# An index past the table for the empty places of the gathered chunks, and a bound on the gathers

### What is the reference?

```python
# p_ij = clip(0.000244141 * w_i * w_j, 0, 1), w_i ~ (1 + i)^-0.5 with mean 1; adj = (uniform < p_ij)
h = jnp.maximum(_layernorm(x), 0.0)
Wh = h @ W
e = leaky_relu((Wh @ a1)[:, None] + (Wh @ a2)[None, :], 0.2)
x = x + elu(softmax(where(adj > 0, e, -9e15), axis=1) @ Wh)
h = jnp.maximum(_layernorm(x), 0.0)
e = leaky_relu(h @ a[:64] + (h @ a[64:]).T, 0.2)
x = x + relu(softmax(where(adj > 0, e, -9e15), axis=1) @ h)
```

### What was edited?

Before, a place's bit share was max(exponent - 127 x 512, 0), and the index the sum of the two values. Now the share is (exponent - (127 + 16) x 512) x valid, which is the old share less 8192 for an edge and 0 for none; the index is the sum plus 8192, so an edge has the same index as before and an empty place has 8192, one past the table. This takes one more operation for each tile, and the reduction and the addition are in two steps with a semaphore between. Every gather has a bound of 8191 and leaves out indices above it. The row buffers are cleared once by GpSimd ahead of its first sums, as empty places now keep what the buffer holds.

```diff
+        number = sb("number", [P, C0])
...
+        numbered, cleared = sem("numbers_made"), sem("rows_cleared")
...
                     G.indirect_dma_start(
                         chunk_rows(L, cur, c), None, table_d[L.n],
-                        bass.IndirectOffsetOnAxis(ap=col(index_all, cur.chunk + c), axis=0)
-                    ).then_inc(L.rows_in[cur.slot], 16)
+                        bass.IndirectOffsetOnAxis(ap=col(index_all, cur.chunk + c), axis=0),
+                        bounds_check=N - 1, oob_is_err=False).then_inc(L.rows_in[cur.slot], 16)
...
                     G.indirect_dma_start(
                         chunk_rows(L, s.tile, c), None, table_d[L.n],
-                        bass.IndirectOffsetOnAxis(ap=col(index_all, s.tile.chunk + c), axis=0)
-                    ).then_inc(L.rows_in[s.slot], 16)
+                        bass.IndirectOffsetOnAxis(ap=col(index_all, s.tile.chunk + c), axis=0),
+                        bounds_check=N - 1, oob_is_err=False).then_inc(L.rows_in[s.slot], 16)
...
             make_consts()
+            for r in range(ROWS):
+                G.memset(rows[r][:, :], 0.0).then_inc(cleared, 1)
+            pool.wait_ge(cleared, ROWS)
             sum_columns(first_table)
...
-                c.inc(V.tensor_scalar(triples[:, :, 1], exponent[:, 0:n], 127.0 * WORDS, 0.0, ALU.subtract, ALU.max))
+                c.inc(V.scalar_tensor_tensor(out=triples[:, :, 1], in0=exponent[:, 0:n], scalar=(127.0 + BITS) * WORDS,
+                                             in1=valid[:, 0:n], op0=ALU.subtract, op1=ALU.mult))
...
-                with nc.allow_low_precision(reason="whole numbers below 8192"):
-                    V.tensor_reduce(col(index_all, t.chunk, n), e[:, :, 0:2], AX.X, ALU.add).then_inc(indexed, 1)
-                yield
+                if t.p:
+                    dve.wait_ge(indexed, t.p)
+                V.tensor_reduce(number[:, 0:n], e[:, :, 0:2], AX.X, ALU.add).then_inc(numbered, 1)
                 V.tensor_copy(col(target_all, t.chunk, n), e[:, :, 2]).then_inc(targeted, 1)
+                yield
+                dve.wait_ge(numbered, t.p + 1)
+                V.tensor_scalar(col(index_all, t.chunk, n), number[:, 0:n], float(N), None, ALU.add).then_inc(indexed, 1)
                 yield
```

More of the change, by code:

```diff
@@ L1095, in index_of @@
                 e = edges_at(t, 0, n).rearrange("p (c v) -> p c v", v=3)
-                with nc.allow_low_precision(reason="whole numbers below 8192"):
-                    V.tensor_reduce(col(index_all, t.chunk, n), e[:, :, 0:2], AX.X, ALU.add).then_inc(indexed, 1)
+                if t.p:
+                    dve.wait_ge(indexed, t.p)
+                V.tensor_reduce(number[:, 0:n], e[:, :, 0:2], AX.X, ALU.add).then_inc(numbered, 1)
+                V.tensor_copy(col(target_all, t.chunk, n), e[:, :, 2]).then_inc(targeted, 1)
                 yield
-                V.tensor_copy(col(target_all, t.chunk, n), e[:, :, 2]).then_inc(targeted, 1)
+                dve.wait_ge(numbered, t.p + 1)
+                V.tensor_scalar(col(index_all, t.chunk, n), number[:, 0:n], float(N), None, ALU.add).then_inc(indexed, 1)
                 yield
```

### What did one profiled run look like?

How to read it: one execution, slowest core, us unless ns; L and a number is a source line. 1 busy time by engine, 2 the same in 40 slices (tenths; PEclk the granted TensorE clock), 3 DMA queues, 4 the chain that set the end, 5 groups by cost and what they waited for, 6 DMA issues and landing times.

```text
span 1056.5 us, 20820 instructions
## 1 busy us (share of the span) xinstructions
PE 735.2 (70%) x6156; PEld 505.6 (48%) x6221; DVE 658.7 (62%) x3962; ACT 703.2 (67%) x931; POOL 451.7 (43%) x608
## 2 busy tenths in 40 slices
PE   0666776977777776667776767676765268787785
PEld 0445564754444433334443444443444167677675
DVE  7783544465666666766666666666677742567665
ACT  4463547387788989888878888888854224455453
POOL 1033752023432343234324422432256477777772
PEclk9976888798887899998889898988875557967776
DMA  9775958499999999999999999999900121222221
GB/s 344 296 297 198 342 184 331 198 340 357 391 387 391 413 422 417 422 417 412 385 420 411 410 422 422 398 409 405 375 26 17 24 32 29 33 43 38 43 43 30
DMA packets 40501, 289.78 MB, mean 274 GB/s; under 512 B 12896, under 2 KB 18400, under 8 KB 23744
## 3 DMA queue, kind: packets, MB, share of 16 engines
q1 hardware_dynamic: 28512, 274.92, 63.8%
q0 software_dynamic: 10688, 11.31, 6.7%
q10 hardware_dynamic: 1184, 2.16, 0.6%
HBM read 281.93 MB, written 6.42 MB: 273 GB/s over the span
## 4 chain that ended last, share of the span: by engine, by line
PE 23%; DVE 21%; POOL 16%; issue 14%; DMA 4%; DVEq 1%; ACT 1%; POOLq 0%; ACTq 0%
POOL adj L638 14%; PE packed L1584 14%; DMA adj<-in_adj 3%; DVE found L1024 2%; PE starts_ps L1608 2%; PE edges_ps L1608 2%; PE sum_ps L1653 2%; PE s_ps L1628 2%; DVE ranked L1063 1%; DVE dots L1261 1%; DVE place L1120 1%; DVE lower L1047 1%; DVE probsT L1180 1%; DVE bits L1053 1%; DVE lower L1066 1%
## 5 line engine op out<-in xcount | busy, mean ns | idle before, releaser
L791 ACT ACTIVATE signs<-adj,minus_half 128x4096 bf16<-128x4096 int32 x128 | 473.5, 3700 | 44.6 <-issue 30.6
L1584 PE MATMUL packed<-signs,weights 128*128 128x512 bf16 x968 | 284.6, 446 | 20.3 <-ACT signs L791 13.0
L628 POOL DMA_INDIRECT rows<-table,index_all x167 | 161.0, 964 | 87.8 <-issue 48.1
L638 POOL DMA_INDIRECT adj<-table,index_all x167 | 158.7, 950 | 60.2 <-issue 60.2
L1584 PEld LDWEIGHTS packed<-signs,weights 128*128 128x128 bf16 x1024 | 109.5, 111 | 151.6 <-issue 69.7
L670 POOL TENSOR_SCALAR pair_b<-pair_b 128x128 f32<-128x128 f32 x32 | 17.4, 543 | 315.8 <-ACT pair_b L832 315.8
L1024 DVE MAX8 found<-packed 128x8 f32<-128x256 f32 (+1 forms) x136 | 49.5, 407 | 154.8 <-PE packed L1584 154.5
L1653 PE MATMUL sum_ps<-rows,probsT 128*128 128x64 f32 x334 | 62.7, 329 | 81.1 <-DVE probsT L1180 81.1
L815 ACT ACTIVATE agg<-s_ps,s_slope 128x256 f32<-128x256 f32 (+3 forms) x72 | 36.5, 507 | 113.8 <-issue 98.7
L1653 PEld LDWEIGHTS sum_ps<-rows,probsT 128*128 128x128 f32 x334 | 53.4, 234 | 115.3 <-DVE probsT L1180 115.3
L1628 PE MATMUL s_ps<-identity,adj 128*128 128x128 f32 x226 | 64.5, 410 | 42.1 <-DMA adj<-table,index_all 41.9
(11 more groups left out here) (181 smaller groups left out, 1456.8 us busy)
## 6 DMA issues: line engine op xcount, KB each, us to landing
adj<-in_adj SPq DMA_DIRECT2D x128, 2048.0 KB, 13.6
rows<-table,index_all POOLq DMA_INDIRECT x167, 6.5
adj<-table,index_all POOLq DMA_INDIRECT x167, 2.6
table<-table SPq DMA_DIRECT2D x32, 66.0 KB, 12.5
out<-x_all SPq DMA_DIRECT2D x16, 128.0 KB
table<-table ACTq DMA_DIRECT2D x1, 1848.0 KB, 7.7
x_all<-in_x SPq DMA_DIRECT2D x1, 1792.0 KB, 7.5
table<-table ACTq DMA_DIRECT2D x1, 264.0 KB, 3.9
```

Of the source, the lines that this page charges most:

```text
L628: G.indirect_dma_start(chunk_rows(L, cur, c), None, table_d[L.n], bass.IndirectOffsetOnAxis(ap=col(index_all, cur.chunk + c), axis=0)).the ...
L638: G.indirect_dma_start(chunk_rows(L, s.tile, c), None, table_d[L.n], bass.IndirectOffsetOnAxis(ap=col(index_all, s.tile.chunk + c), axis=0 ...
L791: A.activation(signs[h][:, :], adj[cur.par][:, h * HALF:(h + 1) * HALF], ACT.Sign, bias=minus_half[:, :], accum_out=col(degree_all, 2 * cu ...
L1584: last = T.matmul(packed[cur.par][:, :], weights[:, bit * P:(bit + 1) * P], signs[h][:, b * WORDS:(b + 1) * WORDS], start=False, stop=(bit ...
```

### How fast was the old version?

| | before |
|---|---|
| median of 3 runs | 1053.88 us |
| profiled execution: its own time | 1058.26 us |
| its span | 1056.5 us |
| mean granted TensorE clock | 0.808 |
| PE / DVE / ACT / POOL busy | 735.2 / 658.7 / 703.2 / 451.7 us |
| gathers of layer one (L628), of layer two (L638) | 161.0 us, 158.7 us |
| chain that ended last | PE 23%, DVE 21%, POOL 16%, issue 14%, DMA 4% |

### What was predicted before the run?

DMA engines were taken to limit the adj stream, POOL's gather issue layer two. 1054 - 4 (transfers) + 1 (head) + 1 (bound) = 1052, less 2 for skipped work: 1050 us, range 1030 to 1072.

### What happened to the run time?

Run time went up by 1.0%.

The kernel became slower: 1067.38 us median of 4 runs (1065.84 to 1069.89) against 1054.95 us before (1053.32 to 1056.17), a ratio of 1.0104 with a 95% interval of 1.0065 to 1.0142. The profiled execution took 1066.83 us with a span of 1065.1 us, against 1058.26 and 1056.5; the granted clock was 0.809 against 0.808. The profiled execution of the kernel before is slower than its median, so the two spans differ by 8.6 us where the medians differ by 12.4.

What follows compares the result with a forecast made beforehand.

Steps and rivals of the forecast that it cites:

- the bound was priced at 1 us in all: On the gather instructions, which pace layer two: the added bound was allowed 1 us over the whole kernel.
- The time of a gather is fixed by its 128 indices: Gather instruction on POOL: 938 to 1129 ns for full chunks of any content, so taken as fixed by its index count.
- the 2 us that it gave to work spared by skipping: Gather instruction: a skipped index may spare it some work, weighed at another 2 us gained.
- The rival: Layer two: a bound lengthening all 167 gathers by 0.1 us adds 17 us, less 4, giving 1067 us; slower overall 0.33.
- Four microseconds from fewer transfers in the stream: Saturated adj stream: some 110 gathers save 0.053 us each, about 6 us, of which 4 counted as the head is not saturated.
- One operation per tile free, memsets off the path: DVE's added operation, 16 us of work, fits its free time in the stream; POOL's eight memsets precede any gather.
- the 1 us for the head: Head of the kernel: the added DVE operation per tile costs perhaps 1 us there.

### Why was the prediction wrong?

The forecast was 1050 us, 4 us faster, with 1030 to 1072 as the range. The measured 1067.38 us lies in the range but on the other side of before: the kernel became slower where a gain was forecast.

**The step that failed: the bound was priced at 1 us in all.** The forecast saw that in layer two only the gather instruction counts, and then gave no reason for so small a price. The bound adds 53 ns to every indirect DMA on GpSimd: 997 ns instead of 944. In layer two nothing hides that. The gathers are issued back to back with a gap of 0.30 us that did not change, so their 167 starts span 217.8 us instead of 208.4. This is the main cause, and it was shown by itself: with the bound added to the kernel before and nothing else changed, the kernel took 1065.37 us against 1059.37 on the same chip (ratio 1.0074), with 997 ns and 217.4 us. With the memsets and the operation per tile but no bound, and the index clamped so that empty places fetch the last row, it took 1056.71 us (ratio 1.0004), with 944 ns and 208.4 us.

**The time of a gather is fixed by its 128 indices: right.** The forecast took this from its narrow spread, and it held for a given instruction whatever its indices were: 997 ns with nothing left out, with 22% of the bytes left out, and with all rows left out. So the 2 us that it gave to work spared by skipping were not there. The Trainium skill, "Perfetto Trace Analysis", section "DMA Instruction — SWDGE (GPSIMD)", says that the interval shown for such an instruction ends when the last GpSimd processor has written its descriptors, and does not contain the movement of data. The trace agrees: with 0.19 MB moved instead of 11.31 the interval was the same 997 ns.

**The rival had the mechanism and was given too little.** The forecast named a bound that lengthens every gather as the strongest way to the slow side, but at a guessed 0.1 us, for 1067 us. The size was half of that: 167 x 0.053 = 8.9 us. That the median came to 1067.38 all the same is luck. The rival's sum had 8 us too many for the bound and took off 4 us for fewer transfers that were not there. The change measured 1.0104, and 1.0092 when it was repeated, each some 0.3 to 0.4% either way, so about 10 to 11 us, of which the bound explains 9.

**Four microseconds from fewer transfers in the stream: not there.** The share of empty places was right: with 16384 edges expected in 21376 places it is 23%, written as 24, and 22% fewer bytes were moved. The step then took the time of the gathers' packets, 71 us of 16 engines, and counted a quarter of the stream's part as time won, because those engines are always busy there. The gathers' packets did shrink to 45 us. But the adj loads' own packets, the same 274.92 MB, then took 64.1% of 1065.1 = 683 us of 16 engines instead of 63.8% of 1056.5 = 674. With all rows left out, the gathers fell to 9 us and adj's packets took 682. So beside the 26 us that the gathers' packets gave up, adj's took 9 us more, and the mean rate from 300 to 700 us was 406 to 412 GB/s in all of the profiles. On one chip the same kernel with the empty places clamped to the last row, so that all is fetched, and with them left out took 1066.51 and 1067.33 us. Leaving every row out gave 6.4 us back against the bound alone. By bytes that makes an estimate of 1.5 us for the 2.52 of 11.12 MB that the change leaves out, which is below what the runs resolve.

**One operation per tile free, memsets off the path: right in the sum, wrong in one reason.** With the operation and the memsets but no bound, and every place fetched, the kernel was 1.0004 times before (0.9970 to 1.0038); the 1 us for the head is too small to be seen or ruled out by this. The memsets were called off the path because GpSimd had nothing to do then. What they touch is VectorE: its first constant took 3.59 us instead of 0.43 beside 3.39 us of memsets. No cost of it can be seen: with the memsets moved behind GpSimd's column sums the constant took 0.43 us again, the sums still started at 66.5 us instead of 65.6, and the kernel was no faster (1.0144 times before, where the whole change was 1.0104).

Left open is a small difference within the stream. The three profiles in which some rows are left out issue the last load of adj at 756.8 to 758.1 us, those in which none or all are, before included, at 751.1 to 755.1. About 2 us come back at the end: from the last gather's start to the end of the span it is 14.0 to 14.8 us where rows are left out and 15.9 to 17.0 where all are fetched. The medians do not resolve the sum, and no run isolated the cause.

### What carries over to other kernels?

Price a change of gathers by what paces them. Where they followed each other on GpSimd, an index cost the same whether its row was fetched, left out or useless, and a bound cost 53 ns for each 128 indices: it made the stage longer even when all rows were left out. By the same sum, fewer gathers would help there at 1.25 us each, not emptier ones; no run here tried that. In a stream with busy DMA engines, do not count the packets' time as time won: here the gathers' packets took 26 us of 16 engines less and adj's took 9 us more, and the stream ended no earlier. Bytes against its GB/s give a smaller sum, 11.31 - 8.79 = 2.52 MB in both layers, or 1.26 MB at 410 GB/s = 3 us in layer one, and even that was not seen.

### What did the runs show of the hardware?

- The bound costs 52 to 54 ns for each gather of 128 indices (median 945 to 997 or 999 in layer one, 944 to 997 in layer two), and the part of the places out of bounds does not change it. On the other chip the gathers with a bound took 1000 ns in layer two; none without it was profiled there.
- Places left out take nearly all of their bytes away (0.19 MB remain of 11.31 with all of them out), but the queue keeps its packets: 10688 with 11.31, with 8.79 and with 0.19 MB, only smaller. The page's line on packets before and after:

```profile
DMA packets 40501, 289.78 MB, mean 274 GB/s; under 512 B 12896, under 2 KB 18400, under 8 KB 23744
```

```profile
DMA packets 40504, 287.28 MB, mean 270 GB/s; under 512 B 13900, under 2 KB 19838, under 8 KB 23744
```

- Adj's packets took 673 to 674 us of 16 engines in the four kernels that fetch every row and 682 to 684 us in the four that leave rows out, whether a quarter or all of them. This was not expected and its cause is not known.
- GpSimd's memsets held a VectorE operation for their whole length: the making of word_row, a constant, from 3.73 us, took 3.59 us beside memsets from 3.65 us that took 3.39 us, and 0.43 us without them. The Trainium skill, "SBUF — State Buffer", section "SBUF: two separate sides", describes the port pair that the two engines share as an exclusive lock held for a whole instruction. The trace agrees as far as it goes: an even share would have made the 0.43 us about twice as long, and the operation ended at 7.32 us, 0.28 us behind the last of the eight memsets at 7.04.
